# Cutting the last three steps of a recommendation tower into half steps, and summing the dense inputs of its first layer before the interaction is copied

## The chip, the cores and the metric

The kernel runs on one core of a Trainium2 chip. A core has five engines with instruction streams of their own: TensorE (PE, matrix products, with its weight loads shown apart as PEld), VectorE (DVE), ScalarE (ACT), GpSimd (POOL) and SyncE (SP), and 16 DMA engines that all of them feed. Every engine runs its stream in order and waits on semaphores. The metric is the device time of one execution in microseconds (us), lower is better; a run's median stands for a kernel.

## The reference, cut to what matters

There are 2048 rows (samples). For each row 16 table rows of 16 numbers are looked up, met with 39 vectors of 16 numbers in a bilinear interaction, and sent with 16 dense inputs through three layers.

```python
e = jnp.stack([tbl_0[ids[:, 0]], ..., tbl_15[ids[:, 15]]], axis=1)   # (2048, 16, 16)
A = jnp.repeat(x0, s, axis=1)                                        # x0 = r_x0 (2048, 39, 16)
Bm = jnp.repeat(xl, f, axis=2).reshape(b, s * f, d)                  # xl = e
z = jnp.einsum('bnh,bnd,nk,khd,kd->bkh', A, Bm, alpha, w, hv[..., 0])
h = jnp.concatenate([z.reshape(z.shape[0], -1), dense_ctx], axis=1)  # 256 + 16
h = jnp.maximum(h @ W_top1 + b_top1, 0.0)                            # 272 -> 512
h = jnp.maximum(h @ W_top2 + b_top2, 0.0)                            # 512 -> 256
y = h @ W_top3                                                       # 256 -> 1
```

## The kernel before

The rows go through in eight steps of 256. Six small tables are looked up ahead of the steps by comparisons and matrix products (the first 62 us); the ten others are gathered from memory by GpSimd, one indirect DMA for each table and each 128 rows, 160 in all, in row order and without a wait from the second group of rows on (`gather`, L310 to 326). A list `UNITS` says which rows make one unit of work: seven wide units of 256 rows (0 to 6) and two narrow ones of 128 (7 and 8, the halves of the last step). "The gathers of a step" below are 20, those of a narrow unit 10; the last ten are waited for in three parts.

For each unit u the engines do this, in the names of the code:

- TensorE `transpose_e` (L546) waits for the unit's gathers and turns the gathered rows into a bank of PSUM; ScalarE copies it to `e_t` in two pieces (L387, L388; `empty("eT", u)`).
- TensorE `spread_e(u, c)`, c = 0 to 2 (L582), spreads the embeddings over partitions into three banks, `e_rep`; VectorE multiplies them with `x` into five products (L496, `prod`, four buffers).
- TensorE `contract(k, u)`, k = 0 to 4 (L595), sums each product into the bank `zp`; ScalarE copies that to `z` (L379).
- TensorE `first_layer(g, u)`, g = 0 and 1, fills two banks `a0` and `a1`. In each it does two blocks of four: two products of the dense inputs, cast to bf16 in parts (L608, L609), then two of `z` (L611). It waits for the copy of `z` ahead of all four. ScalarE takes the bank to `h1` with bias and ReLU (L394, L395).
- `second_layer` (L621; ScalarE L398, L399) and `third_layer` (L630; ScalarE copy and store L405, L407).

The layers of unit u run among the pieces of unit u + 1, so that TensorE has something to do while VectorE multiplies. For u = 1, 2, 3, 7 TensorE's order is transpose, first layer g0 of u - 1, the three spreads, first layer g1, contractions 0 and 1, second layer, contractions 2 and 3, third layer, contraction 4. For u = 4, 5, 6 (`FIRST_LAYER_FIRST`) both parts of the first layer stand ahead of the transpose. Unit 8 has an order of its own, written out by hand.

The transposed embeddings and the layers share four banks in turn (`scratch`, `NSC = 4`); the list `USES` gives the order in which they are filled, and ScalarE empties them in that same order. VectorE also transposes the x of a step three steps ahead (L438, L439), SP stores it and loads it back spread over partitions (`load_x`, L257), which waits for the products of the step two before.

Of the kernel before, what the change touches and what calls it, by code (L numbers as in the profile page):

```python
# [11 lines left out]
P = 128  # L12
B = 2048
# [79 lines left out]
UNITS = [(s, 0, W) for s in range(STEPS - 1)] + [(STEPS - 1, 0, P), (STEPS - 1, P, P)]  # L93
LAST = len(UNITS) - 1

# [7 lines left out]
FIRST_LAYER_FIRST = (4, 5, 6)  # L103


def uses_of(u):
    layers = [(name, u - 1) for name in ("a0", "a1", "b")] if u > 0 else []
    y = [("y", u - 1)] if u > 0 else []
    if u < LAST:
        if u in FIRST_LAYER_FIRST:  # L110
            return layers[:2] + [("eT", u)] + layers[2:] + y
        return [("eT", u)] + layers + y
    if u == LAST:
        a0, a1, b = layers
        return [("e0", u), a0, ("e1", u), a1, b, ("e2", u)] + y
    return layers + y

USES = [use for u in range(LAST + 2) for use in uses_of(u)]  # L120


def interaction_tower(nc, T, out):
    with ExitStack() as ctx:
# [84 lines left out]
        gathered = [sem(f"gathered{s}") for s in range(STEPS)]  # L209
# [28 lines left out]
        def _(sp):  # L238
# [70 lines left out]
        def _(pool):  # L309
# [7 lines left out]
            for g in range(last):  # L317
                if g == 0:
                    pool.wait_ge(ids_in[0], 16)
                if g == SUB:  # L320
                    pool.wait_ge(ids_in[1], 16)
                for t in GATHERED:
                    gather(g, t, gathered[g // SUB])
# [5 lines left out]
        def _(act):  # L329
# [87 lines left out]
            for u in range(LAST + 2):  # L417
                if u > 0:
                    copy_z(u - 1)
                for name, of in uses_of(u):  # L420
                    empty(name, of)
# [82 lines left out]
        def _(pe):  # L504
# [41 lines left out]
            def transpose_e(u):  # L546
                s, at, wd = UNITS[u]
                pe.wait_ge(gathered[s], 16 * len(GATHERED) * (wd // P))
                dst, full = fill("eT", u)
                for w in range(2):  # L550
                    for j in range(wd // P):
                        ins = nc.tensor.transpose(dst[0:E_ROWS[w], w * W + j * P:w * W + (j + 1) * P],  # L552
                                                  e_nat[:, SUB * s + j, E_COL0[w]:E_COL0[w] + E_ROWS[w]], ident)
# [46 lines left out]
            def first_layer(g, u):  # L600
                s, at, wd = UNITS[u]
                dst, full = fill(f"a{g}", u)
                pe.wait_ge(z_ready, u + 1)
                b = slice(s * W + at, s * W + at + wd)
                for mm in range(2):
                    part, cols = slice(mm * W, mm * W + wd), slice((2 * g + mm) * P, (2 * g + mm + 1) * P)
                    w_at = B + (2 * g + mm) * P
                    nc.tensor.matmul(dst[:, part], dense_parts[:, w_at:w_at + P], dense_parts[:, b], start=True, stop=False)  # L608
                    nc.tensor.matmul(dst[:, part], dense_parts[LOW, N1 + w_at:N1 + w_at + P], dense_parts[LOW, b], start=False, stop=False)  # L609
                    for a in range(2):  # L610
                        ins = nc.tensor.matmul(dst[:, part], w1[:, a, cols], z[:, a, 0:wd], start=False, stop=a == 1)  # L611
                ins.then_inc(full, 1)
# [38 lines left out]
            for u in range(LAST):  # L651
                if u == 1:
                    pe.wait_ge(mlp_in, 32)
                    pe.wait_ge(dense_ready, 3)
                if u in FIRST_LAYER_FIRST:
                    first_layer(0, u - 1)
                    first_layer(1, u - 1)
                transpose_e(u)
                if u > 0 and u not in FIRST_LAYER_FIRST:
                    first_layer(0, u - 1)  # L660
                for c in range(3):
                    spread_e(u, c)
                if u > 0 and u not in FIRST_LAYER_FIRST:
                    first_layer(1, u - 1)
# [119 lines left out]
```

## Time and profile before

| | us |
|---|---|
| median of 3 runs | 245.18 (243.57 to 246.38) |
| the profiled execution, its own time | 245.71 |
| its span from first to last instruction | 243.8 |
| TensorE busy | 198.5 (81% of the span) |
| VectorE busy | 151.0 (62%) |
| GpSimd busy | 158.7 (65%), all of it gathers |

A busy engine is not the bound by itself: TensorE's share is a mean over a lookup part, eight steps and a tail with different limits. The chain of work that ended last runs 55% of the span through the gathers on GpSimd and then through single products on VectorE and layers on TensorE.

### The profile page before, as it was taken

What the parts mean: (1) busy time and instruction counts of PE and PEld (TensorE: products, weight loads), DVE (VectorE), ACT (ScalarE), POOL (GpSimd) and SP (SyncE); (2) the same over time, 40 slices, a digit from 0 to 9 for tenths busy, and PEclk for the clock granted to TensorE, in tenths of its full rate; (3) what the DMA queues carried; (4) which work ended last, traced back from release to release, by engine and by line L of the source; (5) the groups of instructions that cost most, each with busy time, mean ns of one, the idle gap of its engine ahead of it and who ended that gap; (6) DMA issues with size and microseconds to landing.
All of it is one profiled execution on the core that took longest, in us unless ns stands there. A gap on an engine that the chain in (4) does not pass through costs nothing.

```text
span 243.8 us, 4004 instructions
## 1 busy us (share of the span) xinstructions
PE 198.5 (81%) x1658; PEld 127.7 (52%) x1658; DVE 151.0 (62%) x148; ACT 54.7 (22%) x125; POOL 158.7 (65%) x164
## 2 busy tenths in 40 slices
PE   0039899997668999996699886988698679999985
PEld 0017365863423675673377454646365454775754
DVE  3459999999599595595059507931970394440720
ACT  2300372371201113112111230113012203123222
POOL 3787777878777777777777777777777777400000
PEclk9999999999988999999599999999999999999999
DMA  5999999794911989999898399269988000000000
GB/s 156 248 332 391 296 408 300 155 339 156 269 46 37 242 281 336 206 350 265 182 417 163 59 264 285 46 123 334 209 313 199 7 9 6 8 0 3 0 3 0
DMA packets 36483, 45.34 MB, mean 186 GB/s; under 512 B 26633, under 2 KB 29938, under 8 KB 33138
## 3 DMA queue, kind: packets, MB, share of 16 engines
q1 hardware_dynamic: 31328, 43.76, 58.9%
q0 software_dynamic: 5120, 1.32, 5.3%
q8 instruction: 13, 0.21, 0.4%
q14 instruction: 4, 0.03, 0.0%
q10 hardware_dynamic: 18, 0.01, 0.0%
HBM read 39.80 MB, written 5.28 MB: 185 GB/s over the span
## 4 chain that ended last, share of the span: by engine, by line
POOL 55%; issue 24%; PE 15%; DVE 3%; ACT 1%; DMA 1%; SPq 0%; ACTq 0%
POOL e_nat L312 55%; PE bank L621 4%; PE bank L611 4%; PE bank L595 3%; DVE prod L496 3%; PE bank L582 1%; PE bank L630 1%; PE bank L609 1%; DMA ids<-in_ids_dram 1%; ACT z L379 1%; PE bank L608 1%; ACT y L405 0%; SPq L259 0%; ACT h L399 0%; ACT h L394 0%
## 5 line engine op out<-in xcount | busy, mean ns | idle before, releaser
L312 POOL DMA_INDIRECT e_nat<-in_tbl_dram,ids x160 | 158.5, 991 | 51.3 <-issue 48.5
L496 DVE TENSOR_TENSOR prod<-x_odd,bank 128x2048 f32<-128x2048 f32 (+1 forms) x25 | 44.9, 1855 | 41.9 <-issue 32.7
L496 DVE TENSOR_TENSOR prod<-x_even,bank 128x2048 f32<-128x2048 f32 x20 | 44.3, 2282 | 30.6 <-issue 28.0
L595 PE MATMUL bank<-prod,c_all 128*32 128x256 f32 (+1 forms) x720 | 45.8, 368 | 10.2 <-DVE prod L496 10.2
L523 PE MATMUL bank<-late,small_parts 125*64 125x512 bf16 x216 | 36.2, 402 | 17.9 <-DVE late L473 17.5
L611 PE MATMUL bank<-z,late 128*128 128x256 f32 (+1 forms) x144 | 38.8, 394 | 0.0
L473 DVE TENSOR_SCALAR late<-x_odd,const 125x2048 bf16<-125x2048 f16 x54 | 36.3, 744 | 2.6 <-DMA x_odd<-idx 2.6
L523 PEld LDWEIGHTS bank<-late,small_parts 125*64 125x64 bf16 x216 | 20.5, 114 | 32.3 <-issue 17.7
L595 PEld LDWEIGHTS bank<-prod,c_all 128*32 128x32 f32 x720 | 21.6, 110 | 29.0 <-DVE prod L496 13.2
L621 PE MATMUL bank<-h,late 128*128 128x256 f32 (+1 forms) x144 | 30.3, 362 | 0.3 <-ACT h L395 0.3
L621 PEld LDWEIGHTS bank<-h,late 128*128 128x128 f32 x144 | 24.5, 190 | 5.9 <-issue 2.9
L611 PEld LDWEIGHTS bank<-z,late 128*128 128x128 f32 x144 | 24.1, 196 | 5.8 <-issue 0.4
L582 PE MATMUL bank<-e_t,sel_e 80*128 80x256 f32 (+4 forms) x72 | 19.9, 366 | 2.7 <-ACT e_t L387 2.7
L394 ACT ACTIVATE h<-bank,vectors 128x256 f32<-128x256 f32 (+1 forms) x18 | 8.1, 451 | 51.6 <-PE bank L611 51.6
L398 ACT ACTIVATE h<-bank,vectors 128x256 f32<-128x256 f32 (+1 forms) x9 | 4.1, 452 | 54.5 <-PE bank L621 54.5
L582 PEld LDWEIGHTS bank<-e_t,sel_e 112*128 112x128 f32 (+2 forms) x72 | 11.1, 190 | 5.1 <-issue 2.9
L582 PE MATMUL bank<-oh_t,sel_o 128*128 128x256 bf16 (+1 forms) x63 | 13.5, 261 | 0.0
L608 PE MATMUL bank<-dense_parts 128*128 128x256 bf16 (+1 forms) x36 | 9.7, 268 | 4.6 <-ACT z L379 4.6
L438 DVE STREAM_TRANSPOSE x_t<-x_nat 128x512 f32<-128x512 f32 x16 | 11.0, 685 | 2.2 <-DMA x_nat<-in_r_x_dram 2.2
L552 PE MATMUL bank<-const,e_nat 128*80 128x128 f32 (+1 forms) x30 | 5.2, 298 | 6.9 <-DMA e_nat<-in_tbl_dram,ids 4.7
L609 PE MATMUL bank<-dense_parts 32*128 32x256 bf16 (+1 forms) x36 | 9.8, 272 | 0.0
L340 ACT ACTIVATE oh_t<-bank 128x512 bf16<-128x512 f32 x12 | 6.2, 602 | 15.8 <-PE bank L523 15.8
(46 smaller groups left out, 109.3 us busy)
## 6 DMA issues: line engine op xcount, KB each, us to landing
x_even<-x_by_f SPq DMA_DIRECT2D x12, 1024.0 KB, 10.6
x_odd<-x_by_f SPq DMA_DIRECT2D x12, 1024.0 KB, 10.4
x_by_f<-x_t SPq DMA_DIRECT2D x32, 160.0 KB, 4.9
x_nat<-in_r_x_dram SPq DMA_DIRECT2D x8, 624.0 KB, 5.5
x_odd<-idx SPq DMA_DIRECT2D x6, 512.0 KB, 7.1
e_nat<-in_tbl_dram,ids POOLq DMA_INDIRECT x160, 4.7
prod<-n_dense_and_weights_dram SPq DMA_DIRECT2D x1, 1536.0 KB, 8.7
prod<-in_sel_a_dram SPq DMA_DIRECT2D x1, 1280.0 KB, 11.2
```

Of the source, the lines that this page charges most:

```text
L312: nc.gpsimd.indirect_dma_start(e_nat[:, g, n * D:(n + 1) * D], None, T[f"tbl_{t}"], bass.IndirectOffsetOnAxis(ap=ids[:, g, t:t + 1], axis= ...
L394: nc.scalar.activation(h1[:, m, 0:wd], src[:, 0:wd], ACT.Relu, bias=b1[:, m:m + 1])
L438: nc.vector.transpose(x_t[u][:, 0:16, :, j], x_nat[u][:, j, 0:4 * P].rearrange("p (c r a) -> p c a r", c=2, a=2)).then_inc(x_turned[u], 1)
L473: nc.vector.tensor_scalar(onehot[n % NOH][0:VP, :], idx[DENSE.index(t)][0:VP, :], vocab_row[0:VP, row:row + 1], None, ALU.is_equal).then_i ...
L496: nc.vector.tensor_tensor(piece[n % NPR][:, 0:HALF_H * wd].rearrange("p (h n) -> p h n", n=wd), x, e, ALU.mult).then_inc(prod_ready, 1)
L523: ins = nc.tensor.matmul(bank[g][64 * side:64 * side + 64, :], parts, onehot[n % NOH][0:VP, g * 512:(g + 1) * 512], start=c == 0, stop=c = ...
L582: ins = nc.tensor.matmul(e_rep[c][:, l * W:l * W + wd], sel, e, start=n == 0, stop=n == len(terms) - 1)
L595: ins = nc.tensor.matmul(zp[32 * q:32 * q + 32, half * W:half * W + wd], c_all[:, k, pair, :], piece[n % NPR][:, pair * wd:(pair + 1) * wd ...
L608: nc.tensor.matmul(dst[:, part], dense_parts[:, w_at:w_at + P], dense_parts[:, b], start=True, stop=False)
L609: nc.tensor.matmul(dst[:, part], dense_parts[LOW, N1 + w_at:N1 + w_at + P], dense_parts[LOW, b], start=False, stop=False)
L611: ins = nc.tensor.matmul(dst[:, part], w1[:, a, cols], z[:, a, 0:wd], start=False, stop=a == 1)
L621: ins = nc.tensor.matmul(dst[:, m * W:m * W + wd], w2[:, c, m * P:(m + 1) * P], h1[:, c, 0:wd], start=c == 0, stop=c == N1 // P - 1)
```

## The change

`UNITS` becomes five wide units (steps 0 to 4) and six narrow ones (5 to 10, the halves of steps 5, 6 and 7). Each unit has a semaphore of its own for its gathers, and `transpose_e` of a narrow unit waits for 10 gathers of its 128 rows. The order in which GpSimd issues them is the same.

`first_layer` is divided: `dense_layer(g, u)` does the four products of the dense inputs of a bank in unit u itself, for g = 0 behind contraction 2 and for g = 1 behind contraction 4, without a wait for `z`; `first_layer(g, u)` then adds the four products of `z` to the same bank during unit u + 1. The bank is held meanwhile. So that this works in a bank with two halves, the first dense product alone starts the sum of the bank (`start=mm == 0`).

All units but the last have one order on TensorE: transpose, first layer g0, spreads 0 and 1, first layer g1, spread 2, contraction 0, second layer, contractions 1 and 2, dense g0, contraction 3, third layer, contraction 4, dense g1. `FIRST_LAYER_FIRST` is gone. ScalarE's order is now a list apart (`emptied_in`), since banks are no longer emptied in the order in which they are filled.

```diff
-UNITS = [(s, 0, W) for s in range(STEPS - 1)] + [(STEPS - 1, 0, P), (STEPS - 1, P, P)]
+WHOLE = 5
+UNITS = [(s, 0, W) for s in range(WHOLE)] + [(s, at, P) for s in range(WHOLE, STEPS) for at in (0, P)]
 LAST = len(UNITS) - 1
+LAST_UNIT_OF = [max(u for u, unit in enumerate(UNITS) if unit[0] == s) for s in range(STEPS)]
...
-FIRST_LAYER_FIRST = (4, 5, 6)
-
 
 def uses_of(u):
-    layers = [(name, u - 1) for name in ("a0", "a1", "b")] if u > 0 else []
+    layer = [("b", u - 1)] if u > 0 else []
     y = [("y", u - 1)] if u > 0 else []
     if u < LAST:
-        if u in FIRST_LAYER_FIRST:
-            return layers[:2] + [("eT", u)] + layers[2:] + y
-        return [("eT", u)] + layers + y
+        return [("eT", u)] + layer + [("a0", u)] + y + [("a1", u)]
     if u == LAST:
-        a0, a1, b = layers
-        return [("e0", u), a0, ("e1", u), a1, b, ("e2", u)] + y
-    return layers + y
...
-                    sp.wait_ge(prod_ready, NPIECE * (s - 2) + min(2 * (c + 1), NPIECE))
+                    sp.wait_ge(prod_ready, NPIECE * LAST_UNIT_OF[s - 2] + min(2 * (c + 1), NPIECE))
...
-                pe.wait_ge(gathered[s], 16 * len(GATHERED) * (wd // P))
+                pe.wait_ge(gathered[u], 16 * len(GATHERED) * (wd // P))
...
-            def first_layer(g, u):
+            def dense_layer(g, u):
+
                 s, at, wd = UNITS[u]
                 dst, full = fill(f"a{g}", u)
-                pe.wait_ge(z_ready, u + 1)
+                if u == 0:
+                    pe.wait_ge(dense_ready, 3)
                 b = slice(s * W + at, s * W + at + wd)
                 for mm in range(2):
...
+                    nc.tensor.matmul(dst[:, part], dense_parts[:, w_at:w_at + P], dense_parts[:, b], start=mm == 0, stop=False)
                     nc.tensor.matmul(dst[:, part], dense_parts[LOW, N1 + w_at:N1 + w_at + P], dense_parts[LOW, b], start=False, stop=False)
+
+            def first_layer(g, u):
+                wd = UNITS[u][2]
+                k, before = scratch(f"a{g}", u)
+                pe.wait_ge(z_ready, u + 1)
...
                     for a in range(2):
-                        ins = nc.tensor.matmul(dst[:, part], w1[:, a, cols], z[:, a, 0:wd], start=False, stop=a == 1)
-                ins.then_inc(full, 1)
+                        ins = nc.tensor.matmul(sc[k][:, mm * W:mm * W + wd], w1[:, a, cols], z[:, a, 0:wd],
+                                               start=False, stop=mm == 1 and a == 1)
+                ins.then_inc(sc_full[k], 1)
...
+            def unit(u):
+                transpose_e(u)
+                if u > 0:
                     first_layer(0, u - 1)
+                spread_e(u, 0)
+                spread_e(u, 1)
+                if u > 0:
                     first_layer(1, u - 1)
...
+                spread_e(u, 2)
                 contract(0, u)
-                contract(1, u)
                 if u > 0:
                     second_layer(u - 1)
+                contract(1, u)
                 contract(2, u)
+                dense_layer(0, u)
                 contract(3, u)
                 if u > 0:
                     third_layer(u - 1)
                 contract(4, u)
+                dense_layer(1, u)
```

On TensorE, the end of unit 3 and the start of unit 4 stood like this before (L595 contraction 4 of unit 3, L608 and L609 dense products of a bank, L611 those of `z`, L552 transposes, L582 spread):

```order
L595 MATMUL bank3<-prod,c_all 32x256 x8
L608 MATMUL bank5<-dense_parts 128x256
L609 MATMUL bank5<-dense_parts 128x256
L611 MATMUL bank5<-z,late 128x256 x2
L608 MATMUL bank5<-dense_parts 128x256
L609 MATMUL bank5<-dense_parts 128x256
L611 MATMUL bank5<-z,late 128x256 x2
```

Behind these came the same six rows for bank 6, then the transposes into bank 7, then the spreads. Now the same place reads (L601 contraction, L616 and L617 dense, L558 transposes, L628 products of `z`, L588 spread):

```order
L601 MATMUL bank3<-prod,c_all 32x256 x8
L616 MATMUL bank5<-dense_parts 128x256
L617 MATMUL bank5<-dense_parts 128x256
L616 MATMUL bank5<-dense_parts 128x256
L617 MATMUL bank5<-dense_parts 128x256
L558 MATMUL bank6<-const,e_nat 80x128 x2
L558 MATMUL bank6<-const,e_nat 112x128 x2
L628 MATMUL bank7<-z,late 128x256 x4
L588 MATMUL bank0<-e_t,sel_e2 128x256
```

The dense products and the transposes now stand between the last contraction and the first product that reads `z`, and four products of `z` stand between the transposes and the spread.

On ScalarE the same place read before (L379 copy of `z`, L394 and L395 first layer, L387 and L388 copies to `e_t`):

```order
L379 ACTIVATE z<-bank3 128x512
L394 ACTIVATE h1<-bank5,vectors 128x256
L395 ACTIVATE h1<-bank5,vectors 128x256
L394 ACTIVATE h1<-bank6,vectors 128x256
L395 ACTIVATE h1<-bank6,vectors 128x256
L387 ACTIVATE e_t<-bank7 80x256
L388 ACTIVATE e_t<-bank7 112x256
```

and now reads (L385, L393 and L394, L400 and L401 in the same roles):

```order
L385 ACTIVATE z<-bank3 128x512
L393 ACTIVATE e_t<-bank6 80x256
L394 ACTIVATE e_t<-bank6 112x256
L400 ACTIVATE h1<-bank7,vectors 128x256
L401 ACTIVATE h1<-bank7,vectors 128x256
```

The copies to `e_t` have moved ahead of the four activations of the first layer.

## Rows read from the trace of the kernel before

**Rows 1.** Stretches from unit to unit: length, then engines' busy time, PE clock.

```profile
core 0: us, PE busy (x) PEld busy (x) DVE busy (x) ACT busy (x) POOL busy (x), PEclk, DMA share, GB/s
76.80:95.24 18.44, 18.29 (x150) 11.83 (x146) 14.79 (x15) 4.08 (x10) 13.98 (x15) 1.00 0.89 268
117.75:138.30 20.55, 20.55 (x145) 13.12 (x145) 12.68 (x9) 3.54 (x9) 15.37 (x18) 0.87 0.70 203
138.30:160.60 22.30, 18.67 (x146) 11.81 (x145) 12.68 (x9) 4.02 (x10) 16.84 (x18) 1.00 0.68 178
182.90:205.82 22.92, 18.79 (x145) 11.73 (x146) 11.08 (x5) 4.14 (x10) 17.23 (x19) 1.00 0.29 58
205.82:221.20 15.38, 14.89 (x144) 10.80 (x143) 5.74 (x5) 3.77 (x10) 3.55 (x4) 1.00 0.04 4
221.20:234.10 12.90, 11.90 (x145) 8.69 (x144) 5.93 (x5) 3.28 (x12) 0.00 (x0) 1.00 0.01 3
234.10:243.80 9.70, 6.23 (x44) 4.74 (x44) 0.00 (x0) 2.53 (x8) 0.00 (x0) 1.00 0.00 0
```

**Rows 2.** PE's instructions in time, unit 4: start, us, engine, line, operation [idle before].

```profile
139.14 0.27 PE L608 MATMUL bank<-dense_parts 128*128 128x256 bf16 x1 [0.83 <-ACT z L379]
...
139.54 1.13 PE L611 MATMUL bank<-z,late 128*128 128x256 f32 x4
...
146.10 0.67 PE L582 MATMUL bank<-e_t,sel_e 80*128 80x256 f32 x2 [0.85 <-ACT e_t L387]
...
150.17 1.07 PE L595 MATMUL bank<-prod,c_all 128*32 128x256 f32 x16 [0.89 <-DVE prod L496]
152.28 1.07 PE L595 MATMUL bank<-prod,c_all 128*32 128x256 f32 x16 [1.03 <-DVE prod L496]
```

**Rows 3.** The same view, the transposes of units 3 and 6.

```profile
117.75 1.07 PE L552 MATMUL bank<-const,e_nat 128*80 128x128 f32 x4 [3.86 <-DMA e_nat<-in_tbl_dram,ids]
...
190.22 0.63 PE L552 MATMUL bank<-const,e_nat 128*80 128x128 f32 x4 [0.88 <-DMA e_nat<-in_tbl_dram,ids]
```

**Rows 4.** POOL's instructions in time: last gathers of three groups of 128 rows.

```profile
146.89 0.94 POOL L312 DMA_INDIRECT e_nat<-in_tbl_dram,ids  x1 [0.30 <-issue]
...
196.84 0.94 POOL L312 DMA_INDIRECT e_nat<-in_tbl_dram,ids  x1 [0.30 <-issue]
...
209.34 0.94 POOL L312 DMA_INDIRECT e_nat<-in_tbl_dram,ids  x1 [0.30 <-issue]
```

**Rows 5.** Line 312's landing, gathers started from 146 to 147.5, then 208.8 to 211.

```profile
DMA to landing us min/median/max: 7.2/7.6/8.0
...
DMA to landing us min/median/max: 2.3/2.5/2.6
```

**Rows 6.** PE in time: first spread of unit 7, then of unit 8, with what follows.

```profile
209.47 0.39 PE L582 MATMUL bank<-e_t,sel_e 80*128 80x128 f32 x2
...
210.20 0.44 PE L582 MATMUL bank<-e_t,sel_e 112*128 112x128 f32 x2
...
223.86 0.49 PE L582 MATMUL bank<-e_t,sel_e 64*128 64x128 f32 x2
...
225.03 0.27 PE L561 MATMUL bank<-const,e_nat 128*112 128x128 f32 x1
```

**Rows 7.** DVE and PE in time, the products of unit 7 and the end of unit 8.

```profile
210.46 5.74 DVE L496 TENSOR_TENSOR prod<-x_odd,bank 128x1024 f32<-128x1024 f32 x5 [6.32 <-issue]
...
232.14 1.22 DVE L496 TENSOR_TENSOR prod<-x_odd,bank 128x1024 f32<-128x1024 f32 x1 [2.07 <-issue]
...
233.42 0.64 PE L595 MATMUL bank<-prod,c_all 128*32 128x128 f32 x16 [0.41 <-DVE prod L496]
...
234.66 0.22 PE L608 MATMUL bank<-dense_parts 128*128 128x128 bf16 x1 [0.59 <-ACT z L379]
...
234.96 0.71 PE L611 MATMUL bank<-z,late 128*128 128x128 f32 x4
```

**Rows 8.** SP's queue in time: the loads of x for the last step.

```profile
174.56 7.08 SPq L257 DMA_DIRECT2D x_odd<-x_by_f  x3
```

More of the change, by code:

```diff
@@ L99, with emptied_in @@
 assert set(E_WINDOWS[0][:4]) == set(LAST_GATHERS[0]) and all(c > 0 for c in meets([10, 11, 12, 7, 8])) and meets([14]) == [2]
-FIRST_LAYER_FIRST = (4, 5, 6)
 def uses_of(u):
-    layers = [(name, u - 1) for name in ("a0", "a1", "b")] if u > 0 else []
+    layer = [("b", u - 1)] if u > 0 else []
     y = [("y", u - 1)] if u > 0 else []
     if u < LAST:
-        if u in FIRST_LAYER_FIRST:
-            return layers[:2] + [("eT", u)] + layers[2:] + y
-        return [("eT", u)] + layers + y
+        return [("eT", u)] + layer + [("a0", u)] + y + [("a1", u)]
     if u == LAST:
-        a0, a1, b = layers
-        return [("e0", u), a0, ("e1", u), a1, b, ("e2", u)] + y
-    return layers + y
+        return [("e0", u), ("e1", u)] + layer + [("e2", u), ("a0", u)] + y + [("a1", u)]
+    return layer + y
 USES = [use for u in range(LAST + 2) for use in uses_of(u)]
+def emptied_in(u):
+    layers = [(name, u - 1) for name in ("a0", "a1", "b", "y")] if u > 0 else []
+    if u < LAST:
+        return [("eT", u)] + layers
+    if u == LAST:
+        a0, a1, b, y = layers
+        return [("e0", u), a0, ("e1", u), a1, b, ("e2", u), y]
+    return layers
 def interaction_tower(nc, T, out):
@@ L208, in interaction_tower @@
         x_in = [[sem(f"x{c}_in{u}") for u in range(2)] for c in range(3)]
-        gathered = [sem(f"gathered{s}") for s in range(STEPS)]
+        gathered = [sem(f"gathered{u}") for u in range(LAST)]
         gathered_last = [sem(f"gathered_last{c}") for c in range(3)]
@@ L316, in _ @@
             last = STEPS * SUB - 1
[L317 to L323, printed above, removed]
+            for u, (s, at, wd) in enumerate(UNITS[:LAST]):
+                if s < 2 and at == 0:
+                    pool.wait_ge(ids_in[s], 16)
+                for j in range(wd // P):
+                    for t in GATHERED:
+                        gather(SUB * s + at // P + j, t, gathered[u])
             for c, tables in enumerate(LAST_GATHERS):
@@ L419, in _ @@
                     copy_z(u - 1)
-                for name, of in uses_of(u):
+                for name, of in emptied_in(u):
                     empty(name, of)
@@ L673, in _ @@
                 contract(4, u)
+                dense_layer(1, u)
+            for u in range(LAST):
+                unit(u)
             transpose_last(0)
@@ L685, in _ @@
             spread_e(LAST, 2)
+            dense_layer(0, LAST)
             third_layer(LAST - 1)
@@ L688, in _ @@
             contract(4, LAST)
+            dense_layer(1, LAST)
             first_layer(0, LAST)
```

22 lines of the change are left out of this document (6 added, 16 removed).

## The prediction

> **What bounds the kernel now.** Three views, in this order. First the table of stretches, cut at each unit's first instruction on TensorE [rows 1]: it tells work from waiting by unit. A wide unit is 18.3 to 18.8 us of TensorE work. Unit 1 takes 18.44 and has next to no gap; unit 4 takes 22.30 for 18.67 of work, unit 6 takes 22.92 for 18.79. The two narrow units take 15.38 and 12.90, the tail 9.70. VectorE never has more than 14.8 us of a stretch, so it is late at points, not on the whole.
>
> Second, TensorE's instructions in unit 4 [rows 2]: four waits, 0.83 for the copy of `z`, 0.85 for the copy to `e_t`, 0.89 and 1.03 for the first two products. They add up to 3.60, the whole of 22.30 less 18.67. Unit 5 shows the same four. These are chains through ScalarE and VectorE that have no TensorE work beside them.
>
> Third, the gathers. One starts every 0.94 + 0.30 us, so a group of 128 rows takes (196.84 - 146.89)/40 x 10 = 12.49 us and a step 25.0 [rows 4]. That is longer than a unit's work, but the gathers began while the small tables were still being looked up. They catch TensorE at unit 3 (a wait of 3.86, until 117.75) and touch it at unit 6 (0.88, until 190.22) [rows 3]. The last starts at 209.34 and lands within 2.6 [rows 4, 5], at 211.9; the span ends at 243.8. So TensorE is behind at the end, by nearly two narrow units and a tail: what is saved on it after unit 3 comes off the time, until a gather stands in the way.
>
> **The change part by part.** I start at 117.75, where unit 3 waits for gathers that the change doesn't touch. In unit 0 the new dense products lie beside VectorE's multiplications, and the saved work of unit 1 and 2 is lost in the 3.86 that TensorE waits anyway. Unit 3 itself has its dense products of step 3 in place of those of step 2, one for one: until 138.3, as before. Its 20.55 against 18.4 is the clock, 0.87 in that stretch [rows 1], behind the wait.
>
> *Order, wide units.* The wait for `z` (0.83) gets dense g1 as cover, two blocks of 139.54 - 139.14 = 0.40 [rows 2], and the transposes, 0.63 [rows 3]: 1.43. If that cover were gone it costs 0.83 a unit. The wait for `e_t` (0.85) gets the `z` products of g0, twice 1.13 [rows 2]; ScalarE has the copy ahead of the activations now, with only the copy of `z` in front of it. The wait for product 0 (0.89) gets the `z` products of g1 and spread 2; that for product 1 (1.03) gets the second layer. All 3.6 go in units 4 and 5, and in unit 6 all but the 0.88. What is late next is the gather. Unit 4: 18.5, so 138.3 to 156.8.
>
> *First narrow unit (5).* It is the old unit 7 in shape, 14.89 of work [rows 1], with narrow dense products in place of wide ones: four blocks at 0.30 (234.66 to 234.96 [rows 7]) for four at 0.40. 14.5, until 171.3.
>
> *Narrow units 6 to 9.* No such unit stands alone in the trace. From below, half of a wide one, 9.2. From above, the old unit 8: 11.90 of work [rows 1]. That has a first spread over 64 rows, which with its transposes took 225.03 - 223.86 = 1.17, where unit 7's took 210.20 - 209.47 = 0.73 [rows 6]: 11.46 without that 0.44. I take 11.0, near the upper end, since it is the row of the same work; the 0.4 below it is an estimate for transposes in three pieces and single contractions, of which the new order has fewer. Four: 44.0, until 215.3. VectorE needs 5.74 for one [rows 7], so it keeps up.
>
> *Unit 10 and the tail.* The old unit 8, 12.90, less its 1.00 of waits (the last of them 0.41 for product 4 [rows 7], which now has dense g0, the third layer and contraction 3 beside its 1.22), less 0.60 of dense g1, which moves under the copy of `z`: 11.3, until 226.6. The tail of 9.70 loses four dense blocks, 1.2, and its 0.59 wait for `z` [rows 7] is filled by dense g1: 8.5. End at 235.1.
>
> *What the cut costs.* Two narrow units are 22.0 where a wide one is 18.5: 3.5 for step 5 and 3.5 for step 6, 7.0 in all, included above. It is paid so that units 5 to 9 wait for half as many gathers. Their landings: group 10 at 146.89 + 8.0 = 154.9 [rows 4, 5], against unit 5 at 156.8. Group 11 starts its last at 159.4, at most 167.4, against 171.3. Group 12 at most 179.9, against 182.3. Group 13 was there at 190.2 [rows 3], against 193.3. Group 14 by 199.4, against 204.3; group 15 by 211.9, against 215.3. TensorE is just behind the gathers all the way and finds each there, by 1.9 at the least.
>
> *Queues that are moved or added to, at nothing.* GpSimd issues the same gathers in the same order. ScalarE issues two more stores of `y`, behind its activations, where it is idle most of the stretch (3.28 busy of 12.90 [rows 1]). SP's last loads of x wait for the products of the new unit 6, some 174 to 180; they started at 174.56 before and took 7.08 to issue [rows 8], and they are wanted at 206. In unit 0 the wait on the dense inputs stands ahead of contraction 3, and VectorE has made those inputs before its first product, so nothing is queued behind it.
>
> *The sum.* 243.8 - 235.1 = 8.7. The profiled execution took 245.71, 1.91 more than its span, so 237.0 on its scale; the median of the runs is 0.53 below it: **236.5**. The same from the other side: the waits that go are 3.6, 3.6, 4.1, 0.5 and 1.0 in units 4 to 8, each a length less its work [rows 1], 12.8 in all; the dense blocks bring 0.4, 0.6 and 1.2; unit 4 is taken 0.2 under its row; four narrow units for two wide ones take back 44.0 - 37.4 = 6.6. That leaves 8.4, the same but for rounding.
>
> The rows above say that a narrow unit is 0.60 of a wide one. The Trainium skill (TensorE: Matmul & The Clock Gate, Back-to-back issue gap) gives for one warm matmul alone N / 2.4 + 2.5 ns, by which 128 columns cost 0.51 of 256; the same section says that in streams with weight loads narrow matmuls come out dearer than that. By the formula the end would be some 8 us earlier than mine; the trace is nearer to the section's second statement.
>
> **The rivals.**
>
> *Narrow units cost half of a wide one.* Then 9.2 each, unit 5 13.6, unit 10 9.6. TensorE would reach unit 9 before group 14 (199.4) and be held there for about 1: 199.4 + 9.2 + 9.6 + 8.5 = 226.7, time 228.1. Against it stands the 11.90 of the old unit 8. This is what the formula cited above would make of it.
>
> *A gather is late after all.* The margins are 1.9 at unit 5 and 3.1 at unit 8, and both groups land beside loads of x; the 3.86 at unit 3 shows what that can do. A wait of 2 costs 2, and if the clock then falls as in unit 3, another 20.55 - 18.4 = 2.2: 240.7. For it: the slowest landing in those rows was 8.0. Against: with 8.0 for every group the list above still holds.
>
> *The cut acts as if it weren't there:* narrow units of a step start only when both halves have landed. Step 5 at 162.0, step 6 at 190.2, and the gaps bring the half clock twice. Unit 5 and 6 until 189.7, 7 and 8 from 190.2 until 212.2, then 11.0 + 11.3 + 8.5: 243.0, time 244.4. Against: each unit has a semaphore of its own and waits for 10 gathers.
>
> *Slower: the covers fail in narrow units.* Latencies between engines don't shrink with the width: 0.59 for `z` at 128 columns against 0.83 at 256. The covers halve. If every narrow unit loses the 0.59, the 0.85 and the 0.89 once, that is 2.3 x 6 = 13.8: 250.3. It ends above the time before from 8.7/6 = 1.45 a unit on. For it: the old unit 8 lost 1.00 of 12.90. Against: that unit had neither dense products nor anything else ahead of `z`; the 0.59 now has 0.6 and two transposes, and a product of 1.22 has 1.4 of spread and `z` products.
>
> **How the numbers follow.** The forecast has 0.68, the late gather 0.13, half-price narrow units 0.07, failing covers 0.08, no effect of the cut 0.04. About 1% (2.4 us) is what a measurement of this kernel can tell from no change: the three runs lie 1.1% apart. Faster by over 1% are the forecast, most of the late gather and the half price: 0.86; within 1% the cut without effect and some late gathers: 0.07; slower the failing covers: 0.07. The forecast's own bounds come from narrow units of 10.2 to 11.9 (five of them: 4.0 down, 4.5 up): 232.5 to 241. The late gather lies within that; together some 8 in 10, so the range is 232 to 241.
>
> **What would show it.** Right: in the stretches of units 4 to 9 PE's busy time within 0.5 of their length; narrow stretches near 11.0; the PE clock at 1.00 from unit 4 on; waits for `z`, `e_t` and the first products absent from the list of waits behind unit 3, or a tenth or two; the transposes of units 5 to 10 without a wait for gathers; the last contraction at about 226. Wrong: a wait on gathers at a narrow unit's transposes with the clock at half behind it; gaps of half a us at each of the old four places; a narrow stretch of 12.5 and more.

## The result, and the profile after

The changed kernel takes **231.61 us** (median of 6 runs, 229.62 to 235.93) where the kernel before took 245.32 in the same comparison (6 runs, 243.57 to 246.75): a ratio of 0.9404, 95% interval 0.9341 to 0.9467. Forecast were 236.5 with a range of 232 to 241: the direction holds, the gain is 5 us larger than forecast, and the time lies 0.4 below the range. The execution that was profiled is one of the longer ones, 233.64 with a span of 231.8; the stretches below are measured against it.

The stretches of the changed kernel, cut at each unit's first transpose as in [rows 1] (units 1, 3, 4, 5, 6, 7, 9, and 10 with all that follows):

```profile
core 0: us, PE busy (x) PEld busy (x) DVE busy (x) ACT busy (x) POOL busy (x), PEclk, DMA share, GB/s
79.42:97.31 17.89, 17.89 (x147) 11.95 (x146) 13.94 (x13) 4.14 (x10) 13.62 (x15) 1.00 0.98 287
...
115.83:133.73 17.90, 17.90 (x145) 11.95 (x145) 12.68 (x9) 4.14 (x10) 13.64 (x15) 1.00 0.99 278
138.06:158.50 20.44, 20.44 (x145) 13.75 (x146) 12.68 (x9) 4.14 (x10) 15.56 (x17) 0.87 0.55 154
158.50:172.40 13.90, 13.90 (x144) 11.01 (x144) 5.74 (x5) 3.63 (x10) 10.55 (x12) 1.00 1.00 272
172.40:182.54 10.14, 10.14 (x145) 8.61 (x144) 5.74 (x5) 3.04 (x11) 7.70 (x9) 1.00 0.53 132
182.54:192.88 10.34, 10.21 (x145) 8.61 (x144) 5.74 (x5) 2.97 (x10) 7.64 (x9) 1.00 0.73 194
...
203.01:213.15 10.14, 10.14 (x145) 8.61 (x144) 5.74 (x5) 2.97 (x10) 5.57 (x6) 1.00 0.08 8
213.15:231.80 18.65, 15.93 (x181) 12.71 (x180) 5.83 (x5) 5.50 (x18) 0.00 (x0) 1.00 0.00 1
```

In every line but that of unit 7 (0.13 of gap) and the last, length and busy time of PE are the same number. Between the second and the third line lies a wait of 4.3, shown below. Inside unit 4, which had 3.60 of gaps [rows 1, 2], there is none. A wide unit at full clock is 17.9, a narrow one 10.14.

What TensorE and its weight loads (PEld) still wait for from 79 to 232 (engine, line, what it waits for: us in total, times, longest):

```profile
PEld bank L558 <- DMA e_nat<-in_tbl_dram,ids: 5.5, 3, 4.4
PE bank L558 <- DMA e_nat<-in_tbl_dram,ids: 4.8, 2, 4.3
PE bank L648 <- ACT h L405: 0.8, 1, 0.8
```

The copies of `z` and `e_t` and VectorE's products are gone from the list. Left are the gathers, twice for TensorE's products and three times for its weight loads, and one wait ahead of the third layer at the very end. The transposes in time show where the gathers still count, as in [rows 3], and where they don't (units 3, 4, 6, 9):

```profile
115.83 0.64 PE L558 MATMUL bank<-const,e_nat 128*80 128x128 f32 x4 [0.56 <-DMA e_nat<-in_tbl_dram,ids]
...
138.06 1.07 PE L558 MATMUL bank<-const,e_nat 128*80 128x128 f32 x4 [4.26 <-DMA e_nat<-in_tbl_dram,ids]
...
172.40 0.42 PE L558 MATMUL bank<-const,e_nat 128*80 128x128 f32 x2
...
203.01 0.42 PE L558 MATMUL bank<-const,e_nat 128*80 128x128 f32 x2
```

The wait that stood at unit 3 (3.86) now stands at unit 4 (4.26), and the slower clock with it: 20.44 at 0.87 instead of 17.9. Its first four transposes take 1.07 where those of unit 3, behind a wait of 0.56, take 0.64. Behind 158.50 one unit waits for a gather: the weight load of unit 8's transposes (192.88) waits 0.27, and TensorE stands still for the 0.13 of unit 7's line. GpSimd's last gather starts at 209.16 (209.34 before, [rows 4]):

```profile
209.16 0.94 POOL L319 DMA_INDIRECT e_nat<-in_tbl_dram,ids  x1 [0.30 <-issue]
```

The last gathers take 2.3 to 2.4 to land, so they are there at 211.6, and the last unit starts at 213.15. Before the change the work behind the last gather was nearly two narrow units and a tail; now it is one unit and a tail. So TensorE is close to the gathers at the end too: an estimate from these numbers is that some 1.5 us of further savings ahead of the last unit would find its last gathers not there yet.

### The profile page after: what moved, and what is told of

The parts are those of the page before. It is cut to its first block, busy times and chain, and to the rows that moved or that the text cites. A ratio compares the mean times of both kernels' runs of the same rounds, so it can differ in the third digit from the quotient of the medians.

```text
span 231.8 us, 4605 instructions
## 1 busy us (share of the span) xinstructions
PE 198.9 (86%) x1940; PEld 140.0 (60%) x1940; DVE 151.7 (65%) x158; ACT 58.8 (25%) x145; POOL 158.5 (68%) x164
## 4 chain that ended last, share of the span: by engine, by line
POOL 60%; issue 19%; PE 15%; DMA 5%; ACT 1%; SPq 0%
POOL e_nat L319 60%; DMA e_nat<-in_tbl_dram,ids 4%; PE bank L601 3%; PE bank L639 3%; PE bank L628 3%; PE bank L588 2%; DMA ids<-in_ids_dram 1%; PE bank L617 1%; PE bank L648 1%; PE bank L616 1%; PE bank L558 0%; PE bank L567 0%; SPq L266 0%; ACT h L405 0%; ACT h L400 0%
## 5 line engine op out<-in xcount | busy, mean ns | idle before, releaser
L502 DVE TENSOR_TENSOR prod<-x_odd,bank 128x1024 f32<-128x1024 f32 (+1 forms) x30 | 45.2, 1570 | 30.7 <-PE bank L588 16.5
L502 DVE TENSOR_TENSOR prod<-x_even,bank 128x2048 f32<-128x2048 f32 (+1 forms) x25 | 44.7, 1854 | 29.5 <-issue 17.3
L601 PE MATMUL bank<-prod,c_all 128*32 128x128 f32 (+1 forms) x880 | 46.8, 326 | 3.6 <-DVE prod L502 3.6
L601 PEld LDWEIGHTS bank<-prod,c_all 128*32 128x32 f32 x880 | 24.3, 109 | 16.9 <-DVE prod L502 5.5
L628 PE MATMUL bank<-z,late 128*128 128x128 f32 (+1 forms) x176 | 33.5, 336 | 0.0
L639 PE MATMUL bank<-h,late 128*128 128x128 f32 (+1 forms) x176 | 31.1, 329 | 0.1
L628 PEld LDWEIGHTS bank<-z,late 128*128 128x128 f32 x176 | 27.1, 198 | 2.5
L588 PE MATMUL bank<-e_t,sel_e 112*128 112x128 f32 (+4 forms) x88 | 22.9, 358 | 0.5 <-ACT e_t L393 0.5
L400 ACT ACTIVATE h<-bank,vectors 128x128 f32<-128x128 f32 (+1 forms) x22 | 9.2, 416 | 34.7 <-PE bank L628 34.7
L588 PEld LDWEIGHTS bank<-e_t,sel_e 112*128 112x128 f32 (+2 forms) x88 | 14.6, 202 | 2.3 <-ACT e_t L393 0.7
L588 PE MATMUL bank<-oh_t,sel_o 128*128 128x128 bf16 (+1 forms) x77 | 15.8, 252 | 0.0
L404 ACT ACTIVATE h<-bank,vectors 128x128 f32<-128x128 f32 (+1 forms) x11 | 4.6, 416 | 34.2 <-PE bank L639 34.2
L558 PE MATMUL bank<-const,e_nat 128*80 128x128 f32 (+1 forms) x30 | 5.7, 302 | 7.2 <-DMA e_nat<-in_tbl_dram,ids 4.8
L616 PE MATMUL bank<-dense_parts 128*128 128x128 bf16 (+1 forms) x44 | 11.2, 254 | 0.0
L617 PE MATMUL bank<-dense_parts 32*128 32x128 bf16 (+1 forms) x44 | 11.0, 249 | 0.0
## 6 DMA issues: line engine op xcount, KB each, us to landing
x_even<-x_by_f SPq DMA_DIRECT2D x12, 1024.0 KB, 13.9
```

The source lines that it names most:

```text
L400: nc.scalar.activation(h1[:, m, 0:wd], src[:, 0:wd], ACT.Relu, bias=b1[:, m:m + 1])
L502: nc.vector.tensor_tensor(piece[n % NPR][:, 0:HALF_H * wd].rearrange("p (h n) -> p h n", n=wd), x, e, ALU.mult).then_inc(prod_ready, 1)
L588: ins = nc.tensor.matmul(e_rep[c][:, l * W:l * W + wd], sel, e, start=n == 0, stop=n == len(terms) - 1)
L601: ins = nc.tensor.matmul(zp[32 * q:32 * q + 32, half * W:half * W + wd], c_all[:, k, pair, :], piece[n % NPR][:, pair * wd:(pair + 1) * wd ...
L628: ins = nc.tensor.matmul(sc[k][:, mm * W:mm * W + wd], w1[:, a, cols], z[:, a, 0:wd], start=False, stop=mm == 1 and a == 1)
L639: ins = nc.tensor.matmul(dst[:, m * W:m * W + wd], w2[:, c, m * P:(m + 1) * P], h1[:, c, 0:wd], start=c == 0, stop=c == N1 // P - 1)
```

## The experiments

The kernels were timed in three groups, each against the kernel before on the same chip (245.59, 246.46 and 246.32 us there). The changed kernel ran again in the second: 232.32 (230.42 to 232.77), ratio 0.9541, interval 0.9446 to 0.9637; its trace has a span of 231.0, with the long wait at unit 4 again (4.27) and narrow units of 10.13 to 10.37. Where runs of different groups are compared below, these differences of the kernel before, up to 0.9, bound what the comparison can tell.

**1. The order and the dense part alone** (`order_alone`): the changed kernel with seven wide units and two narrow ones, as before.

```diff
-WHOLE = 5
+WHOLE = 7
```

> The new order and the dense products ahead, with the units of the kernel before (seven wide, two narrow). Theory (order and cut need each other): TensorE reaches unit 5 at about 158.5 and waits for both halves of step 5 until some 162 to 164, then for step 6 until 190.2, each wait with the half clock behind it: 190.2 + 20.4 + 13.9 + 18.65 = 243.2 of span, 245 us, no change from before (ratio 0.99 to 1.01). Rival (the order alone makes the gain, TensorE's waits being all there was): 3.6 in each of units 4, 5 and 6, 234 us or less, ratio 0.955 or lower.

246.19 (242.09 to 248.01), ratio 0.9948, interval 0.9862 to 1.0035: nothing, as expected. The transposes of units 5 and 6 in its trace, and then unit 6's stretch:

```profile
165.08 1.08 PE L558 MATMUL bank<-const,e_nat 128*80 128x128 f32 x4 [8.54 <-DMA e_nat<-in_tbl_dram,ids]
...
189.29 1.08 PE L558 MATMUL bank<-const,e_nat 128*80 128x128 f32 x4 [4.77 <-DMA e_nat<-in_tbl_dram,ids]
```

```profile
189.29:208.50 19.21, 19.21 (x146) 12.99 (x146) 11.08 (x5) 4.13 (x10) 14.55 (x16) 0.93 0.08 7
```

The units hold no gap inside, as in the changed kernel, but the saved time stands ahead of them: from 165.08 to 189.29 are 24.2, close to the 25.0 of a step's gathers [rows 4] and not the 17.9 of a unit. Behind both waits the clock is lower (unit 6: 19.21 at 0.93).

**2. The cut without the new order** (`cut_alone`): the kernel before with six narrow units, the dense products behind the wait for `z`. Its units 4 to 6 take the order of units 1 to 3, so it differs from the kernel before in two things, and `old_order_one` (run 4) has that order without the cut.

```diff
-UNITS = [(s, 0, W) for s in range(STEPS - 1)] + [(STEPS - 1, 0, P), (STEPS - 1, P, P)]
+WHOLE = 5
+UNITS = [(s, 0, W) for s in range(WHOLE)] + [(s, at, P) for s in range(WHOLE, STEPS) for at in (0, P)]
...
-FIRST_LAYER_FIRST = (4, 5, 6)
+FIRST_LAYER_FIRST = ()
```

> The six narrow units with the old order on TensorE (transpose, g0 with its dense products, three spreads, g1, contractions) in all units, the dense products not ahead. Theory: a wait of about 0.6 for z in every narrow unit and 0.6 and 1.2 of dense work in the tail; unit 4 from 138.3 or where its gathers land, 18.6, unit 5 15.4, four units of 10.8, then 12.9 and 9.7: 238 of span, 240 us, ratio 0.98. Rival (the cut alone makes the gain): 232, ratio 0.945. Rival (the order alone makes it): 245, ratio 1.00.

240.28 (238.79 to 242.53), ratio 0.9836 (0.9748 to 0.9925), as expected. Against `old_order_one`, 250.65, the cut is worth 10.4 us. The cut with the first layer ahead of the transpose, as units 4 to 6 of the kernel before have it, was not run. A narrow unit is here

```profile
192.82:203.67 10.85, 10.51 (x145) 8.75 (x144) 5.74 (x5) 2.85 (x10) 8.20 (x9) 1.00 0.10 8
```

with 0.34 of wait for `z` in it, and none for gathers.

**3. The cut and the order, the dense part behind `z`** (`dense_not_ahead`): the changed kernel, with the dense products put back into `first_layer`.

```diff
+            def first_layer(g, u):
...
+                pe.wait_ge(z_ready, u + 1)
...
+                    nc.tensor.matmul(dst[:, part], dense_parts[:, w_at:w_at + P], dense_parts[:, b], start=True, stop=False)
...
-                dense_layer(0, u)
```

> The changed kernel with the dense products back in the first layer, behind the wait for z; cut and order otherwise as changed. Theory: what the transposes don't cover of the copy of z shows, 0.35 in each of units 4 to 10, and 1.8 more at the end: 4.5 over the changed kernel, 236 us, ratio 0.963. If dense ahead were worth nothing: 232. If it were the main part of the gain: 240 or more.

239.18 (238.32 to 240.65), ratio 0.9766 (0.9685 to 0.9846): the direction was right, the size not, since the dense part ahead is worth 7 us rather than 4.5 (239.18 - 232.32, across groups). Against `cut_alone` the rest of the new order is worth 1.1, and the two intervals overlap: that it gains anything by itself is not shown. A narrow unit of it, and the last unit with what follows:

```profile
182.79:193.58 10.79, 10.45 (x144) 8.67 (x144) 5.74 (x5) 2.85 (x10) 8.05 (x10) 1.00 0.67 182
...
215.17:237.60 22.43, 18.12 (x189) 13.43 (x188) 5.92 (x5) 5.76 (x19) 0.00 (x0) 1.00 0.00 1
```

```profile
183.54 0.22 PE L617 MATMUL bank<-dense_parts 128*128 128x128 bf16 x1 [0.34 <-ACT z L385]
```

Against the changed kernel a narrow unit loses 0.34 to the wait for `z` and has 0.31 more of work (10.45 for 10.14), with the same products in it. The end, 22.43, is 3.8 longer; 1.8 had been expected there.

**4. One order without the rest** (`old_order_one`): the kernel before, its units 4 to 6 in the order of units 1 to 3.

```diff
-FIRST_LAYER_FIRST = (4, 5, 6)
+FIRST_LAYER_FIRST = ()
```

> The kernel before with its list of units that take the first layer ahead of the transpose made empty: the order of units 1, 2, 3 and 7 in 4, 5 and 6 too, nothing else. That order has no wait but the one for z, so TensorE would save some 3 us in each. Theory (what TensorE saves in a wide unit it gives back waiting for the gathers of both halves, and more by the clock): unit 5 waits to 162 or later and runs 20.5, unit 6 waits to 190.2 and runs 20.5, the end some 3 to 5 us later than before, 248 to 250 us, ratio 1.01 to 1.02. Rival (TensorE's waits are all there is): 237, ratio 0.965.

250.65 (246.94 to 254.26), ratio 1.0137 (1.0019 to 1.0255), as expected, if by little. Its units 5 and 6:

```profile
165.65 1.07 PE L552 MATMUL bank<-const,e_nat 128*80 128x128 f32 x4 [11.00 <-DMA e_nat<-in_tbl_dram,ids]
...
190.66 1.08 PE L552 MATMUL bank<-const,e_nat 128*80 128x128 f32 x4 [5.12 <-DMA e_nat<-in_tbl_dram,ids]
```

A tighter order with wide units loses in long waits for gathers and a slower clock behind them (unit 6 takes 20.89 at 0.85) more than it saves.

**5. The cut a step earlier** (`cut_earlier`): `WHOLE = 4`, so that unit 4's 20 gathers are two waits of 10.

> The changed kernel with step 4 cut too (four wide units, eight narrow). Theory (TensorE is packed behind the gathers, and the only wait left is unit 4's for both halves of step 4, until 138.06, with the half clock behind it): unit 4a starts at 133.7 without a wait, 13.9 + 10.14 for the step against 4.3 + 20.4, and unit 5a is 10.1 in place of 13.9: the units come up to the gathers, unit 7a starts at 199.4 where group 14 lands and the last one at 209.5 in place of 213.15: 3 to 3.6 less than the changed kernel, 228 to 229 us. Rival (cutting costs more than it brings once TensorE is packed, 2.4 a step): 233 to 234.

232.54 (230.34 to 238.04), beside 232.32 for the changed kernel: no change; 228 to 229 had been expected, 233 to 234 by the rival. In its trace the wait and the slower clock stand at unit 3, which is still wide:

```profile
116.47 0.63 PE L558 MATMUL bank<-const,e_nat 128*80 128x128 f32 x4 [2.70 <-DMA e_nat<-in_tbl_dram,ids]
```

```profile
116.47:136.04 19.57, 19.57 (x145) 13.00 (x145) 12.68 (x9) 4.14 (x10) 15.00 (x16) 0.91 0.73 212
```

After that TensorE stands still for 0.71, inside a contraction, for which the profile shows no cause, and for 0.21, for a gather, only. The last unit starts at 212.01, in the second trace of the changed kernel at 212.31. That the step of two narrow units takes back (2 x 10.14 - 17.9 = 2.4) what the shorter wait gives fits these numbers, but is not taken apart further. The gathers leave no more room either: the last one starts at 210.21 here, 1.8 ahead of the last unit.

**6. The cut a step later** (`cut_later`): `WHOLE = 6`.

> The changed kernel with step 5 whole (six wide units, four narrow). Theory: unit 5 waits for both halves until 162 to 164 (3.5 to 5.5), is 17.9, or 20.4 if the clock falls, against 13.9 + 10.1; then a first narrow unit of 13.9 in place of 10.1: 1 to 5 us more than the changed kernel, 233 to 236. Rival (the cut of step 5 costs 2.4 and brings nothing, since unit 5 is behind the gathers anyway): 2.4 less, 229.

241.83 (239.33 to 243.62), ratio 0.994 (0.988 to 1.0001): the direction was right, the size far too small. The transposes of its unit 5, and its units 4 and 5:

```profile
164.70 1.08 PE L558 MATMUL bank<-const,e_nat 128*80 128x128 f32 x4 [7.07 <-DMA e_nat<-in_tbl_dram,ids]
```

```profile
137.82:164.70 26.88, 19.81 (x146) 13.37 (x146) 12.68 (x9) 4.13 (x10) 20.17 (x23) 0.88 0.66 190
164.70:184.65 19.95, 19.95 (x145) 13.51 (x146) 11.08 (x5) 4.13 (x10) 15.07 (x17) 0.89 0.73 214
```

Both wide units run behind a wait and at a slower clock; the last unit starts at 218.82, 5.7 later than in the changed kernel. Its traced run is the fastest of its runs, 239.33; why the median lies 2.5 above that, no trace tells.

**7. TensorE kept busy in the wait** (`kept_warm`): 15 products of 128x512 whose result is overwritten, ahead of unit 4's wait for gathers.

```diff
+                if u == 4:
+                    for n in range(15):
+                        nc.tensor.matmul(dst[:, 0:512], dense_parts[:, B:B + P], dense_parts[:, 0:512], start=True, stop=True)
```

> The changed kernel with 15 matmuls of 128x512 bf16 whose result is overwritten, in TensorE's stream ahead of unit 4's wait for its gathers, some 3.3 us into the 4.3 of the wait. Theory (the 2.5 us that unit 4 takes over unit 3 are the clock, which falls in that wait): the granted clock of unit 4 is 1.00, it takes 17.9 in place of 20.4, the rest as before: 2.5 us less, 229 us where the gathers land as in the profiled run. If the 2.5 are something else of unit 4: no change or up to 1 us more.

231.6 (230.46 to 234.36), ratio 0.9506 (0.9391 to 0.9622), no faster than the changed kernel. In the traced run the wait fell at unit 3, not at 4:

```profile
117.18 1.05 PE L561 MATMUL bank<-const,e_nat 128*80 128x128 f32 x4 [3.64 <-DMA e_nat<-in_tbl_dram,ids]
```

So the products covered no wait there and only took their 3.2; unit 4 behind them ran at full clock (17.86), as it does without a wait. The trial says that the wait has no fixed place among units 3 and 4 and nothing on its own question. The traces show what goes with the place: where unit 1 starts at 77.68 and 77.91 (here and in `cut_earlier`), unit 3 has the long wait; where it starts between 78.88 and 80.03 (`cut_later`, both traces of the changed kernel), unit 4 has it.

**8. Nine gathers for each group** (`nine_after`, `nine_whole`, `nine_before`): the changed kernel, the same with seven wide units, and the kernel before, in which table 14 is not looked up; its first 2048 rows are loaded in order by one plain transfer, so GpSimd issues 144 gathers instead of 160.

```diff
+                if t == 14:
+                    return
...
+            act.dma_start(e_nat[:, :, n14 * D:(n14 + 1) * D], T["tbl_14"][0:B].rearrange("(g p) d -> p g d", p=P)).then_inc(straight, 16)
```

> The changed kernel with nine gathers for each 128 rows in place of ten: table 14 is not looked up by its indices but its first 2048 rows are loaded once, in order, by a plain DMA on ScalarE's queue at the start, so part of the lookup is left out. The gathers end some 20 us earlier. Theory (the changed kernel waits for gathers only at units 3 and 4, with the half clock behind, and TensorE is packed from there): no wait at any transpose, 17.9 a wide unit from unit 1 on, 79.4 + 4 x 17.9 + 13.9 + 4 x 10.14 + 18.65 = 224 of span, 226 us, ratio 0.92. Rival (the gathers still bound the end): 8% of the time after unit 4 or more, 218 us or less. Rival (the gathers bound nothing any more): 231.

225.27 (224.92 to 226.19), ratio 0.9185 (0.9136 to 0.9233), as expected. Unit 4 has neither a wait nor a slower clock, nor has any other unit from 1 on:

```profile
132.69:150.59 17.90, 17.90 (x147) 11.96 (x146) 12.68 (x9) 4.13 (x10) 13.43 (x15) 1.00 0.78 221
```

> The same nine gathers in the kernel with the new order and the old units (seven wide, two narrow). Theory (the cut pays only because the gathers are late, and is a price of 2.4 a step otherwise): 79.4 + 6 x 17.9 + 13.9 + 18.65 = 219.3 of span, 221 us, ratio 0.90, so 4.7 us faster than the cut kernel with nine gathers, where with ten it was 14 us slower. Rival (narrow units are better by themselves): slower than the cut kernel with nine.

230.1 (228.16 to 231.19), ratio 0.9381 (0.9286 to 0.9475), slower than `nine_after` and not faster: a miss. Its wide unit 6 still waits for the gathers:

```profile
174.86 0.31 PE L563 MATMUL bank<-const,e_nat 128*80 128x128 f32 x1 [3.31 <-DMA e_nat<-in_tbl_dram,ids]
```

Nine gathers were not few enough to show the bare price of the cut. Read with run 1, across groups, it tells something else: uncut, one gather in ten is worth 246.19 - 230.1 = 16.1 us, cut it is worth 232.32 - 225.27 = 7.1; and the cut is worth 13.9 with ten gathers, 4.8 with nine.

> The same nine gathers in the kernel before. Theory (its units 4 to 6 are bound by TensorE's own waits, and the gathers cost it one wait of 4, a start at half clock, and 0.9): unit 3 from 113.9, 18.4, then 22.3 three times, 15.4, 12.9, 9.7: 237 of span, 239 us, ratio 0.973. Rival (the gathers bound it throughout): 228 or less.

244.68 (240.74 to 246.37), ratio 0.9916 (0.9857 to 0.9976): a smaller gain than expected. No transposes wait for gathers in its trace, but unit 4 is

```profile
140.22:164.12 23.90, 20.30 (x146) 12.63 (x145) 12.68 (x9) 4.03 (x10) 18.11 (x20) 0.93 0.70 184
```

with 3.60 of TensorE's own waits, the same as in [rows 2], and here a slower clock as well: its second contraction takes 1.86 where it took 1.07. In the profile of the kernel before, the same four waits left the clock of unit 4 at 1.00 [rows 1]. The traced execution took 245.41 and the shortest 240.74, and no trace shows whether the clock fell in that one too; nothing is concluded from it.

**9. Dense products in one piece** (`dense_grouped`): the kernel before with the four dense products of a bank ahead of its four of `z`, all behind the wait for `z`.

```diff
-                    nc.tensor.matmul(dst[:, part], dense_parts[:, w_at:w_at + P], dense_parts[:, b], start=True, stop=False)
+                    nc.tensor.matmul(dst[:, part], dense_parts[:, w_at:w_at + P], dense_parts[:, b], start=mm == 0, stop=False)
...
+                for mm in range(2):
+                    part, cols = slice(mm * W, mm * W + wd), slice((2 * g + mm) * P, (2 * g + mm + 1) * P)
```

> The kernel before with the eight products of each first-layer bank in another order: the four of the dense inputs first, then the four of z, all behind the wait for z as before; nothing else. Theory (a wide unit of the changed kernel has 17.9 us of work for 18.3 because each change from products of z in f32 to dense products in bf16 costs about 0.1, and there are four such a unit before and two after): two fewer changes a unit, 18.3 down to 18.1 in the stretches of units 1 and 2. Rival (the 0.4 is something else): 18.3. The time moves by 1 to 2 us at most, which 3 rounds hardly tell.

244.47 (242.37 to 249.75), ratio 0.9907 (0.9857 to 0.9958). The same unit 1 as in [rows 1]:

```profile
78.03:96.30 18.27, 18.12 (x150) 12.00 (x146) 14.80 (x15) 4.08 (x10) 13.78 (x15) 1.00 0.89 253
```

Its work is 18.12 instead of 18.29, with the same products, as expected: 0.17 less. The later wide units show it too (unit 4 18.48 for 18.67). The rows tell where it is. The products of `z` of one bank and what follows them, in the kernel before (half a bank), in `dense_grouped` and in the changed kernel:

```profile
96.60 1.13 PE L611 MATMUL bank<-z,late 128*128 128x256 f32 x4
97.56 0.27 PE L608 MATMUL bank<-dense_parts 128*128 128x256 bf16 x1
...
79.67 1.99 PE L612 MATMUL bank<-z,late 128*128 128x256 f32 x8
81.50 0.60 PE L582 MATMUL bank<-e_t,sel_e 80*128 80x256 f32 x2
...
79.89 1.89 PE L628 MATMUL bank<-z,late 128*128 128x256 f32 x8
81.62 0.60 PE L588 MATMUL bank<-e_t,sel_e 80*128 80x256 f32 x2
```

Two products of `z` behind dense ones take 0.96, so four take 1.92; all four behind the dense ones take 1.83; all four with no dense product just ahead take 1.73. So it costs some 0.1 each time that products of `z` stand right behind dense ones: four times in a unit before, twice in `dense_grouped`, never in the changed kernel, whose wide unit is 0.4 shorter. The expectation put this down to the change from bf16 to f32. The dense product just ahead of `z` also has 32 rows where `z` has 128, and neither was varied by itself, so which of the two it is stays open.

## Why the prediction was right in direction and too small

**What bound the kernel before: right.** TensorE with its own waits after unit 3, with the gathers just ahead of it. `nine_before` takes a tenth of the gathers away and gains 0.8%; `order_alone` takes TensorE's waits away and gains nothing, since the gathers then stop it. The whole gain needs both: the kernel before 245.3, with the cut 240.3, with cut and order 239.2, with the dense part ahead too 232; order and dense part without the cut 246.2. What each term became, in the profiled execution:

| term | forecast | measured |
|---|---|---|
| unit 4 ends at | 156.8 | 158.50 |
| unit 5 | 14.5 | 13.90 |
| units 6 to 9 | 44.0 | 10.14 + 10.34 + 10.13 + 10.14 = 40.75 |
| unit 10 and tail | 11.3 + 8.5 = 19.8 | 18.65 |
| span | 235.1 | 231.8 |

**The step that failed: "I take 11.0, near the upper end, since it is the row of the same work".** It is the largest miss, 3.25 too long for four units (the others, +1.7, -0.6 and -1.15, nearly cancel), and it was drawn from the wrong row. The old unit 8 is no ordinary narrow unit: it is the last one, with transposes, spreads and copies in pieces. Of its 11.90 I took off 0.44 for one spread and 0.46 as an estimate for the other pieces. `cut_alone` shows an ordinary narrow unit with the same products in nearly the same order: 10.51 of work (10.45 in `dense_not_ahead`). So 1.4 of the 11.90 belonged to being last. Row by row, from start to start without the gaps, the old unit 8 against that unit: contractions with the third layer 3.42 against 2.88, first spread 1.17 against 0.73, transposes 0.66 against 0.41, third spread 0.48 against 0.33. I had named these pieces, but gave those other than the first spread half of what they cost (0.46 for 0.94).

The other 0.37 down to 10.14 I had put at nothing. It is the products of `z`, which no longer stand right behind dense ones: four of them take 0.90 in a narrow unit of the changed kernel (172.65 to 173.55) and 0.54 + 0.55 in `cut_alone`, twice in a unit. The wide unit gained in the same way, 18.3 to 17.9, where I had taken 0.2 off its row.

The narrow unit is thus 10.14 / 17.9 = 0.57 of a wide one. For the second layer alone the trace of the changed kernel has, narrow and wide, from its start to that of the next contraction:

```profile
87.38 3.72 PE L639 MATMUL bank<-h,late 128*128 128x256 f32 x16
91.03 0.84 PE L601 MATMUL bank<-prod,c_all 128*32 128x256 f32 x10
...
176.84 2.05 PE L639 MATMUL bank<-h,late 128*128 128x128 f32 x16
178.82 1.08 PE L601 MATMUL bank<-prod,c_all 128*32 128x128 f32 x32
```

1.98 for 3.65, or 0.54. The Trainium skill (TensorE: Matmul & The Clock Gate, Back-to-back issue gap) has 0.51 by its formula for a matmul alone and says that narrow matmuls in streams with weight loads come out dearer than that. The trace agrees: this layer lies between the formula and the 0.60 that I used, nearer to the formula, and the whole unit, 0.57, nearer to the 0.60.

**Where the start of the sum stood: wrong, and it cost 1.7.** I let the wait for gathers and the clock behind it stay at unit 3, where the change touches nothing that is late. In the trace TensorE reaches unit 3 at 115.3 instead of 113.9, though units 1 and 2 are shorter: unit 0 began 1.1 later and took 16.44 instead of 14.90, of which 0.86 are dense g1 behind its last contraction. I had counted all dense products of unit 0 as lying beside VectorE's work. The gathers of step 3 were there at 115.83, 1.9 sooner than before. So the wait at unit 3 shrank to 0.56, the clock stayed up, and TensorE came to unit 4 at 133.8, before the last gather of step 4 had so much as started (134.24). The same wait stood there, and behind it I had counted a full clock. Of this, 20.44 - 17.9 = 2.5 is clock. In other executions the wait falls on unit 3 (`cut_earlier`, `kept_warm`); why unit 0 and the gathers differ by one to two us from one execution to another stays open. What the wait and its clock cost together, wherever they fall, `nine_after` bounds: 232.32 - 225.27 = 7.1 us is what the tenth gather of each group costs the changed kernel.

**The covers: right.** No wait for `z`, `e_t` or a product is left in any unit from 1 on. That the dense products do it, `dense_not_ahead` shows: 0.34 for `z` comes back in narrow units, 0.26 to 0.48 in units 4 and 5. The rival of failing covers is out. Its premise was misread too: 0.59 for `z` at 128 columns against 0.83 at 256 is a wait that does shrink with the width, if not by half. **The gathers behind unit 5: right but for 0.13**, at unit 8, where the group that I had there at 190.2 came at 192.88: 8.7 after its last gather started (184.19), where I had 8.0 as the most. `cut_earlier` shows how small the margin is (0.21 at a unit to which TensorE came 1.1 sooner). The rival of a late gather took place one unit ahead of where I had it. That of narrow units at half price came nearer in time (228.1, my forecast 236.5, measured 231.6), but not in its figure: 10.14 lies 0.94 above its 9.2 and 0.86 below my 11.0.

**What the cut costs and gives: right in kind.** With ten gathers for a group the cut is worth 13.9 (246.19 - 232.32), a step earlier changes nothing, a step later loses most of it. The 7.0 that I charged for it are 2 x (2 x 10.14 - 17.9) = 4.8.

**Unit 10 and the tail** are 1.15 shorter than forecast, and `dense_not_ahead` has 3.8 more there: 2.2 of work (18.12 for 15.93) and 1.6 of gaps. I did not take this end apart further. My check of the sum from the other side also holds a slip: its terms add up to 8.6, not 8.4; the forecast goes by the 8.7 and is not touched.

**The scale.** The forecast set the profiled execution 0.53 above the median. That of the changed kernel lies 2.0 above its own; the 3.3 of the span and this 1.5 are 4.8 of the 4.9 between 236.5 and 231.6. Of the miss on the median, the 1.5 is thus no part of the mechanism.

## What to carry to other kernels

When two resources are nearly level, taking the waits away from one alone gives nothing, since the other then stops it: here the order with the dense part ahead gave nothing, the smaller units 2%, and all of it 5 to 6%. Ask of each saved microsecond whether what it waits for next is there already, and size the units by that. To price a smaller unit, don't take the row of the last one: find or build an ordinary unit of that size, since an end that is cut in pieces holds work that no other has.

## What the runs showed of the hardware that was not expected

- Behind the waits for gathers of 2.70 and more shown here TensorE ran part of the next unit at the lower of its two levels. In the changed kernel the granted clock is 0.50 (1.2 GHz) from 138.06 to 143 and 1.00 (2.4 GHz) from 144 on. What it costs doesn't go by the length of the wait: 20.44 at 0.87 behind 4.26 and 19.58 at 0.91 behind 4.27 (the second trace), 19.57 at 0.91 behind 2.70, 19.95 at 0.89 behind 7.07, 19.21 at 0.93 behind 4.77. Behind 0.56 the clock stayed at 1.00. These waits cost 1.3 to 2.5 more than their length in the unit behind them (over 17.9).
- Products of `z` (f32, 128 rows) right behind dense products (bf16, the last of 32 rows) cost about 0.1 us more than the same products elsewhere (1.92, 1.83 and 1.73 for the four of a bank); which of the two differences does it no run tells.
- One gather landed 8.7 us after its start beside other transfers (184.19 to 192.88, in a stretch with the DMA engines busy for 0.73 of it), and 2.3 to 2.4 where next to nothing else was moved (the last ones, from 207.9 on).
